# Attention values scaled in their PSUM bank, and their chunks in another order at the end of a pass

## The edit

The scaled values are written back into the PSUM bank they are read from, not into a remainder buffer, and the high part is copied from there. So the bank is free when the low part is done (`s_vl`), where it was free once the values were scaled (`s_vs`), and the two waits that kept the remainder buffers apart go. Turning, scaling and splitting the first chunk moves from the seventh step of the query part to the sixth, ahead of the last value projection, and the second chunk moves ahead of the first output product of the seventh. On VectorE the two remainders of the next pass come ahead of the last chunk of values, where they came behind it.

```diff
-                  [("p", 2, 2, 0, 12), ("o", 1), ("w", 0)],
-                  [("v", 0), ("out", 2, 0), ("p", 2, 2, 12, MM), ("v", 1), ("out", 2, 1), ("k",), ("v", 2), ("o", 2),
-                   ("w", 2)]]
+                  [("o", 1), ("v", 0), ("p", 2, 2, 0, 12), ("w", 0)],
+                  [("v", 1), ("out", 2, 0), ("p", 2, 2, 12, MM), ("out", 2, 1), ("k",), ("v", 2), ("o", 2), ("w", 2)]]
...
-                    found.append((s_vs, 3, piece[1]))
+                    found.append((s_vl, 3, piece[1]))
...
-                        if j is not None:
-                            dve.wait_ge(s_sc, j * NU + NU + 2)
-                    if c == 2:
-                        dve.wait_ge(s_vl, n - 2)
-                    raw = rb[c % 2][0:TR, 0:nt * P].rearrange("p (t h d) -> p t h d", t=nt, h=2)
-                    nc.vector.tensor_tensor(raw, bank[0:TR, 0:nt * P].rearrange("p (t h d) -> p t h d", t=nt, h=2),
-                                            es[:, 1, t0:t0 + nt, :].unsqueeze(3).broadcast_to([TR, nt, 2, DH]),
+                    raw = bank[0:TR, 0:nt * P].rearrange("p (t h d) -> p t h d", t=nt, h=2)
+                    nc.vector.tensor_tensor(raw, raw, es[:, 1, t0:t0 + nt, :].unsqueeze(3).broadcast_to([TR, nt, 2, DH]),
                                             ALU.mult).then_inc(s_vs, 1)
...
-                        elif piece[0] != "k":
-                            read(j, piece)
-                        if piece == ("v", 2):
-
-                            dve.wait_ge(s_vl, j * 3 + 6)
+                        elif piece[0] == "k":
                             for n in range(2):
                                 remainder(j + 1, n, TR, 512)
+                        else:
+                            read(j, piece)
...
-                    pe.wait_ge(s_vs, j * 3 + 3)
+                    pe.wait_ge(s_vl, j * 3 + 3)
```

More of the change, by code:

```diff
@@ L720, in use @@
             key = {"p": lambda: (s_vt, piece[2]) if piece[1] == 2 else (s_lo[piece[1]], piece[2]),
-                   "v": lambda: (s_vs, piece[1]), "o": lambda: (s_ot, piece[1])}[piece[0]]()
+                   "v": lambda: (s_vl, piece[1]), "o": lambda: (s_ot, piece[1])}[piece[0]]()
             table = START_READ if j is None else LAST_READ if is_last(j) else READ
```

## The program it belongs to

```python
def _phi(x, rf, m):
    norms_sq = jnp.sum(x * x, axis=-1, keepdims=True)
    proj = jnp.einsum('bhtd,md->bhtm', x, rf)
    scale = jnp.exp(-norms_sq * 0.5) / math.sqrt(m)
    return jnp.concatenate([jnp.cos(proj), jnp.sin(proj)], axis=-1) * scale
...
Q, K, V = (heads(wq), heads(wk), heads(wv))
Qf = _phi(Q, rf, m)
Kf = _phi(K, rf, m)
KV = jnp.einsum('bhnd,bhnv->bhdv', Kf, V)
QKV = jnp.einsum('bhnd,bhdv->bhnv', Qf, KV)
K_sum = jnp.sum(Kf, axis=2)
Z = jnp.maximum(jnp.einsum('bhnd,bhd->bhn', Qf, K_sum)[..., None], 1e-06)
out = (QKV / Z).transpose(0, 2, 1, 3).reshape(B, T, D)
return out @ wo.T
```

## Where the time went without the edit

| | us |
|---|---|
| time, median of 3 runs | 1600.78 |
| lowest and highest | 1598.2, 1608.25 |
| the profiled execution | 1602.33 |
| its span in the profile | 1600.6 |
| PE busy in the span | 1400.6 (88%) |
| DVE busy | 980.1 (61%) |
| ACT busy | 719.3 (45%) |
| one attention stretch, 665 to 765: PE, DVE, ACT busy | 96.04, 60.44, 56.56 |
| the same, last attention stretch, 1065 to 1165 | 83.49, 61.84, 53.30 |

### Profiler output for the unedited kernel

The page is one execution under the profiler, slowest core; times in us unless marked ns, Lnnn a source line. Parts: engine busy times, 40 slices in busy tenths (PEclk is TensorE's granted clock), DMA queues, the critical chain, the costliest instruction groups (busy, mean ns, idle before and its releaser), DMA issues. The chain is left out here.

```text
span 1600.6 us, 28858 instructions
## 1 busy us (share of the span) xinstructions
PE 1400.6 (88%) x9668; PEld 1113.4 (70%) x9669; DVE 980.1 (61%) x1946; ACT 719.3 (45%) x1112; POOL 146.6 (9%) x254
## 2 busy tenths in 40 slices
PE   1998988878999999999899999998869986799993
PEld 1776766666877868778687786876748875566662
DVE  6777767749366394663936739367355656655553
ACT  3333232246555465564555645546410006554453
POOL 4443443400000000000000000000010000000000
PEclk9999999989999999999999999898569997899997
DMA  4212124140010010100101001020144546122121
GB/s 144 84 66 98 61 93 145 66 146 27 1 56 0 13 42 0 55 0 13 42 0 55 0 13 42 0 91 16 55 148 137 163 147 260 43 84 80 62 67 51
DMA packets 50743, 106.88 MB, mean 67 GB/s; under 512 B 16562, under 2 KB 31154, under 8 KB 50324
## 3 DMA queue, kind: packets, MB, share of 16 engines
q1 hardware_dynamic: 50708, 106.43, 19.7%
HBM read 74.17 MB, written 32.25 MB: 66 GB/s over the span
## 5 line engine op out<-in xcount | busy, mean ns | idle before, releaser
L1158 PE MATMUL a_psg<-a_x,a_wt 128*128 128x500 f32 (+1 forms) x1728 | 391.2, 375 | 9.8 <-DVE a_x L1000 4.6
L1158 PEld LDWEIGHTS a_psg<-a_x,a_wt 128*128 128x128 f32 x1728 | 301.7, 200 | 75.6 <-issue 21.1
L872 ACT ACTIVATE a_qf<-a_r 125x512 f32<-125x512 f32 (+2 forms) x176 | 103.0, 585 | 177.2 <-PE a_psa L1255 114.5
L1255 PEld LDWEIGHTS a_psa<-a_kv,a_qf 128*125 128x125 f32 x1280 | 161.3, 207 | 9.1 <-issue 7.4
L1255 PE MATMUL a_psa<-a_kv,a_qf 128*125 128x65 f32 x1280 | 162.0, 289 | 4.8 <-ACT a_qf L873 4.8
L409 DVE TENSOR_SCALAR n_ohs<-n_iotas,n_edget 125x1256 bf16<-125x1256 int16 x236 | 130.7, 554 | 44.8 <-issue 29.9
L1024 DVE SCALAR_TENSOR_TENSOR a_r<-a_u,a_psf 125x512 f32<-125x512 f32 (+2 forms) x176 | 110.3, 627 | 53.2 <-ACT a_u L861 51.8
L861 ACT ACTIVATE a_u<-a_psf,a_cround 125x512 f32<-125x512 f32 (+2 forms) x176 | 107.5, 643 | 63.3 <-PE a_psf L1198 39.7
L496 PE MATMUL n_psa<-n_ohd,n_ohs 125*128 125x75 bf16 x2320 | 105.0, 204 | 24.9 <-DVE n_ohd L412 18.8
L1499 PE MATMUL o_pso<-a_x,o_oh 128*125 128x512 f32 x480 | 117.3, 404 | 5.7 <-DVE o_oh L1417 5.7
L873 ACT ACTIVATE a_qf<-a_u,a_cquarter 125x512 f32<-125x512 f32 (+2 forms) x176 | 117.2, 666 | 0.0
(11 more groups left out here) (266 smaller groups left out, 2106.3 us busy)
## 6 DMA issues: line engine op xcount, KB each, us to landing
a_x<-at_scr SPq DMA_DIRECT2D x12, 625.0 KB, 8.8
at_scr<-n_at SPq DMA_DIRECT2D x50, 125.0 KB, 1.9
n_xin<-in_x_dram SPq DMA_DIRECT2D x12, 512.0 KB, 4.3
o_x<-in_x_dram SPq DMA_DIRECT2D x12, 512.0 KB, 4.0
a_x<-x_scr SPq DMA_DIRECT2D x12, 512.0 KB, 4.2
o_of<-o_scr SPq DMA_DIRECT2D x12, 500.0 KB, 6.0
y_scr<-n_y SPq DMA_DIRECT2D x10, 512.0 KB, 2.7
a_wraw<-in_wk_dram SPq DMA_DIRECT2D x10, 512.0 KB, 3.3
```

The lines of the kernel that those rows point to most:

```text
L872: nc.scalar.activation(sin_out, rb[n % 2][0:rows, 0:size], ACT.Sin, scale=-TWO_PI)
L1158: ins = nc.tensor.matmul(bank[:, 0:size], wt[:, m, pw, k, :], xa[:, px, k, o:o + size], start=(n == 0), stop=(n == MM - 1))
L1255: ins = nc.tensor.matmul(acc[h][0:TR, i * DV:(i + 1) * DV], qf[:, h, f, i * TR:(i + 1) * TR], kv[:, h, f, :], start=(f == 0), stop=(f == N ...
```

## Timing with the edit

The kernel now needs 1.6% more time.

The changed kernel takes 1628.47 us (median of 6 runs, 1623.9 to 1631.99), the kernel before 1603.52 us beside it (6 runs). The ratio is 1.0157 with a 95% interval of 1.0135 to 1.0179: slower by 1.6%, about 25 us.

A forecast was written before the change was run, and what follows sets the result against it. TensorE was taken as busy nearly throughout, waiting for VectorE only at seven pass boundaries. These gave between -5.6 and +5 us, taken as +2 us with most at low clock and a later first pass: 1603 us, range 1593 to 1610.

The forecast's parts named there:

- The remainders: Pass boundary: last chunk's values follow the remainder pair, so the next pass's first projection starts some 2.0 us later.
- this one wait of some 3 us: Pass boundary: TensorE's single wait of some 3 us, said to replace two shorter ones, 1.64 and 2.21 us.
- several boundaries: Pass boundaries where the clock is low: stretch about 1.5 us longer, key-value product 1.3 us later, 0.7 us net loss.
- the 2 us that it took for all passes: Seven boundaries: between -5.6 and +5 us, taken as +2 us with most at low clock and a slightly later first pass.
- The first chunk: Before the pass boundary: values started earlier while VectorE waits for a split weight, so the last scaled output comes sooner.
- the 1.64 us wait: Pass boundary: TensorE's wait for VectorE's last scaled outputs, 1.64 us, claimed to go.
- The copies out of PSUM: VectorE's copies from PSUM: claimed slower, 678 ns against 426 for 512 columns.
- The strongest other way: Pass boundaries: longer wait keeps clock low for some 5 us more work, about 2.5 us each; 1620 us, chance 0.05.

## Looking back

### Why the prediction was wrong

I predicted 1603 us, within 1593 to 1610, and gave 5% to slower by over 1%. Measured were 1628.47 us beside 1603.52.

**The main cause.** Two moves in the order of a pass end cost more than a third one gains, and one of the two was not in the prediction's sum at all. The figures are lengths of the seven passes of the attention loop, one traced execution of each kernel. The first chunk of values a step earlier is worth 22.8 us (698.5 us with the scaling in the bank alone, 675.7 with this move added). The second chunk ahead of the end of the last value projection costs 16.7 us (675.7 to 692.4), and the next pass's remainders ahead of the last chunk cost 16.8 us (675.7 to 692.5). Together these two cost 39.7 us (675.7 to 715.4), which leaves the kernel 17.0 us longer there than before. With both undone the kernel took 1582.36 us, 0.9883 of before; with the remainders alone undone it took 1597.79, with the second chunk alone undone 1599.21 us. The ratios of the whole times, over several executions each, say about the same: 19.7 us gained, 16.7 and 17.1 lost by either move, 43.9 by both.

**The second chunk: the step that the prediction left out.** The prediction gave this move no term: it had waits only at the pass boundaries and nothing for the query part ahead of them. It didn't follow the rotation of the three PSUM banks. A bank is given to the piece that stands three places further in the list of pieces by their end, and the move puts the last projection three places behind the turned outputs of the second chunk. The projection then waits 2.45 us in each of seven passes, 17.1 us in all, for ScalarE's copy of those outputs, which stands behind four sines. With this chunk alone put back the wait was gone, and with the copy alone moved ahead of the sines it fell to 2.6 us in all; the time came down to 1599.21 and 1599.49 us. The query parts of the seven passes took 385.5 us before, 396.3 with the change, and 373.3 with this chunk put back.

**The remainders: the right mechanism, a little over the stated size.** The prediction said that the last chunk's values now follow the pair of remainders, that the next pass's first projection waits for their low part, that this one wait of some 3 us replaces two shorter ones, and that at low clock the stretch behind it is about 1.5 us longer. With the gain of the first chunk in it, it had a pass between 0.8 us shorter and 0.7 us longer. The wait is there, 3.8 us in each pass of the changed kernel. From the first key angles to the first key-value product the seven boundaries took 66.9 us before and 75.4 with the change, and the key parts behind them 245.4 and 242.8 us. That is 5.9 us longer together, 0.84 us a pass. The low clock, which the prediction had at "several boundaries" and then at most of them, was there at all seven (30.3 us at half clock in all), and the 2 us that it took for all passes and the later start of the first were too few: 5.9 us, and 2.3 at the entry to the first pass.

Before the change the low clock at the boundary had cost nothing. The boundary that starts at 664.64 us had a spell of it, and the one that starts at 763.37 had none:

```profile
664.64 0.97 PE L1198 MATMUL a_psf<-a_bd,a_kt 64*125 64x256 f32 x12
...
674.18 0.45 PE L1220 MATMUL a_psa<-a_kh,a_vh 125*65 125x512 f32 x1 [0.69 <-DVE a_kl L1067]
...
763.37 0.97 PE L1198 MATMUL a_psf<-a_bd,a_kt 64*125 64x256 f32 x12
```

From 664.64 to 674.18 us and from 763.37 to 772.91 us it is 9.54 us both times, and the other five boundaries took 9.5 or 9.6 us, all with some work at half clock. VectorE's low key features ended last, and the slower products only shortened TensorE's wait for them, from 2.21 to 0.69 us. With the remainders ahead the gate holds back the projection itself, and its slower work comes behind the wait. The move has to be compared with the boundary that the first chunk alone gives, which is shorter than the one before the change (56.6 us against 66.9 over seven passes) and which the prediction didn't work out. With both moves undone the product started 8.1 us after the start of the key angles (752.08 to 760.16), at full clock; with the remainders ahead and the second chunk put back it was 11.6 us (764.92 to 776.51), and the two pieces of the projection took 2.45 us each, where they had taken 1.41 and 1.40. Over the seven passes this added only 3.0 us of idle time (27.1 to 30.1) but 44.3 us at half clock (17.1 to 61.4) and 13.8 us of busy time.

**The first chunk: right sign, too small.** The prediction had VectorE fill a stretch where it waited for a split weight, the last scaled outputs come sooner, and the 1.64 us wait go. In the changed kernel that wait is gone from the loop. All moves together were put at a gain of 0.8 us a pass at the most. With this move alone beside the bank it is 3.3 us a pass, 2.8 of it busy time (667.9 to 648.6 us over seven passes), as the time at half clock falls from 61.4 to 17.1 us. Of the 22.8 us, 15.9 lie at the boundaries (72.5 to 56.6), whose 27.3 us at half clock go. The same edit turned the scaled outputs of the second chunk ahead of the last projection; no run took the two apart, so what each is worth isn't shown.

**The copies out of PSUM: right.** The prediction had 678 ns for 512 columns against 426; it was 692, and with the scaling in the bank alone the kernel took 1604.19 us, 1.0006 of before.

**The strongest other way,** 1620 us by a longer wait that keeps the clock low, had the direction and about the time. In the two traces that it compares it isn't the mechanism, though: the time at half clock is 68.3 us before and 71.7 after, and TensorE's busy time fell by 2.3 us. At the boundaries the time at half clock did rise, from 21.9 to 30.3 us, 1.2 us a pass and not some 5. The whole of the difference in the passes is idle time, +19.3 us. What the clock does shows only when the moves are taken apart.

**On the clock.** The remainders ahead added 44.3 us at half clock and 13.8 us of busy time. In another run the changed kernel's first projection of a pass waited for the low parts of two chunks of values and not of all three; that added 61.4 us at half clock and 26.9 us of busy time, and the kernel took 1640.89 us. That is 0.31 and 0.44 us for each us at half clock. The Trainium skill, page "TensorE: Matmul & The Clock Gate", section "Terms", puts the penalty of the gate at the throttled time times one less the ratio, so half of it at half clock: an estimate of 22.2 and 30.7 us. The measurements are below that, and they decide.

**What stays open.** Why the clock was low for so much longer when the first projection waited for two chunks (133.1 us at half clock, 38.2 us idle) than with the remainders put back (27.3 us at half clock, 40.6 us idle). Both have the 2.45 us wait for the copy; at the boundary the first has one wait of 2.8 us ahead of the product, the second two of 1.3 and 1.4 us. Of the 133.1 us, 109.2 lie in the query parts and none at the boundaries. No run changed the clock and nothing else.

### What to carry to other kernels

Where buffers go round by position in a list of pieces, moving one piece hands every later piece another buffer: write down who frees each one, and when that engine gets to it, before pricing the move by the work it shifts. Take a change of several moves apart in a table of two by two; here the one good move was worth 22.8 us and hidden by two bad ones that looked harmless, and either of them undone alone looked like the whole cause. And where TensorE is close to busy throughout, put its time at half clock beside its idle time, since with like idle time two of these kernels differed by 22.9 us of busy time (671.5 and 648.6). Ask also what stands behind the wait: slow products ahead of a wait for another engine cost nothing here, and behind it they made the pass longer.

### What the runs showed of the hardware

I had not expected that kernels with like idle time differ so much in granted clock. In the seven passes 27.0 us of idle time went with 68.3 us at half clock in the kernel before and 27.1 us with 17.1 us after the first chunk alone was moved. The boundary waits of the first are 1.64 us, and after it up to 2.2; those of the second are 0.21, 0.90 and 1.50 us. A spell of half clock can also be free: the boundary before the change took 9.54 us with one and without. Less idle time can also go with more time at half clock: in the changed kernel, letting the first projection of a pass wait for two chunks' low parts in place of three took 8.0 us off the idle time, added 61.4 us at half clock, and made the kernel 12 us slower (1628.47 to 1640.89).
